# VectorE's Newton step, projection and a square placed elsewhere in the group; GpSimd's splits cut into pieces

### Which function is being tuned?

```python
def _hyperbolic_project(x, curvature):
    sqrt_c = jnp.sqrt(jnp.maximum(jnp.abs(curvature), EPS))
    norm = jnp.linalg.norm(x, axis=-1, keepdims=True)
    scaled_norm = sqrt_c * norm
    return x * (jnp.tanh(scaled_norm) / (scaled_norm + EPS))

def _hyperbolic_distance(q, k, curvature):
    q_norm2 = jnp.sum(q * q, axis=-1, keepdims=True)
    k_norm2_t = jnp.swapaxes(jnp.sum(k * k, axis=-1, keepdims=True), -2, -1)
    dist2 = q_norm2 + k_norm2_t - 2.0 * jnp.einsum('bhld,bhsd->bhls', q, k)
    denom = jnp.maximum((1.0 - q_norm2) * (1.0 - k_norm2_t), EPS)
    return jnp.arccosh(jnp.maximum(1.0 + 2.0 * dist2 / denom, 1.0 + EPS)) / (sqrt_c + EPS)
...
q, k, v = (_hyperbolic_project(t, curvature) for t in (q, k, v))
q = q * jax.nn.sigmoid(radial_weights)[None]
attn = jax.nn.softmax(-_hyperbolic_distance(q, k, curvature) / math.sqrt(HEAD_DIM), axis=-1)
out = jnp.einsum('bhls,bhsd->bhld', attn, v)
```

### What does the change do?

In `body` of VectorE `norm_newton` goes ahead of the first `head_u`; `project_to_ball` goes from the head of the step to behind that `head_u`, followed by the square of y_hat, which was GpSimd's; one `sum_squares` of g = 3 goes ahead of an `add_bias`. On GpSimd the splits of a batch go from the end of step g = 1 to step g = 2, where they begin when the products of that step's heads are done and are cut into four pieces between additions.

```diff
@@ -1022,16 +1022,10 @@
                 ysq = YSQ[:].rearrange("p (h d) -> p h d", d=2 * HD)
                 nc.gpsimd.tensor_tensor(ysq, YP[:, :, t, :], YP[:, :, t, :], ALU.mult).then_inc(S["ysq_ready"], 1)
 
-            def square_yhat(b):
-                need(pool, "yhat_ready", b + 1, alone=True)
-                need(pool, "scal_ready", b, alone=True)
-                nc.gpsimd.tensor_tensor(YH2[:], YH[:], YH[:], ALU.mult).then_inc(S["yhsq_ready"], 1)
-
-            def split_rows(b, before):
-
-                qk = row_slots(b)
+            def split_highs(b, before):
+
+                both = row_slots(b).rearrange("p a h m r -> p (a h) m r")
                 yh = YH[:].rearrange("p (a m d) -> p a m d", a=NH, d=HD)
-                both = qk.rearrange("p a h m r -> p (a h) m r")
                 need(pool, "yhat_ready", b + 1, alone=True)
 
                 if before is not None:
@@ -1041,19 +1035,24 @@
                 link(base + 1, "split_chain", nc.gpsimd.tensor_copy(both[:, :, :, 0:8], yh))
                 need(pool, "yhsq_ready", b + 1, alone=True)
                 link(base + 2, "split_chain", nc.gpsimd.tensor_tensor(yh, yh, both[:, :, :, 0:8], ALU.subtract))
-                link(base + 3, "split_chain", nc.gpsimd.tensor_copy(both[:, :, :, 8:16], yh))
-
-            def split_lows(b, spread):
+
+            def split_middles(b):
+
+                both = row_slots(b).rearrange("p a h m r -> p (a h) m r")
+                yh = YH[:].rearrange("p (a m d) -> p a m d", a=NH, d=HD)
+                link(b * 7 + 3, "split_chain", nc.gpsimd.tensor_copy(both[:, :, :, 8:16], yh))
+
+            def split_lows(b, a, spread):
 
                 qk = row_slots(b)
                 rest = YH[:].rearrange("p (a h m d) -> p a h m d", a=2, h=NH // 2, d=HD)
-                for a, c3, ones, twos in ((0, 32, (16, 40), (24,)), (1, 40, (24, 32), (16,))):
-                    nc.gpsimd.tensor_tensor(qk[:, a, :, :, c3:c3 + 8], rest[:, a], qk[:, a, :, :, 8:16], ALU.subtract)
-                    if spread:
-                        for c in ones:
-                            nc.gpsimd.tensor_copy(qk[:, a, :, :, c:c + 8], qk[:, a, :, :, 0:8])
-                        for c in twos:
-                            nc.gpsimd.tensor_copy(qk[:, a, :, :, c:c + 8], qk[:, a, :, :, 8:16])
+                c3, ones, twos = ((32, (16, 40), (24,)), (40, (24, 32), (16,)))[a]
+                nc.gpsimd.tensor_tensor(qk[:, a, :, :, c3:c3 + 8], rest[:, a], qk[:, a, :, :, 8:16], ALU.subtract)
+                if spread:
+                    for c in ones:
+                        nc.gpsimd.tensor_copy(qk[:, a, :, :, c:c + 8], qk[:, a, :, :, 0:8])
+                    for c in twos:
+                        nc.gpsimd.tensor_copy(qk[:, a, :, :, c:c + 8], qk[:, a, :, :, 8:16])
 
             def split_scalars(b):
 
@@ -1101,30 +1100,37 @@
                 pool.wait_ge(S["x_loaded"], 16 * 2 * QT)
                 for k in range(2 * QT):
                     nc.gpsimd.tensor_tensor(XR[:, k, :], XP[:, k, :], BOB[:], ALU.add).then_inc(S["xres_ready"], 1)
-                split_rows(0, None)
-                split_lows(0, False)
+                split_highs(0, None)
+                split_middles(0)
+                split_lows(0, 0, False)
+                split_lows(0, 1, False)
                 split_scalars(0)
 
             def body(pool, i, has, g, pre, proj):
                 b = (i - g) // QT + 1
+                late = g == 2 and pre
+                if late:
+                    need(pool, "u_done", 8 * i + 8, alone=True)
+                    split_highs(b, i - 3 if has(-4) else None)
                 if has(0):
                     add(i, 0)
+                if late:
+                    split_middles(b)
                 if g > 1 and proj:
                     square_y(i + 6, g - 2)
                 if g == 0 and has(-1) and has(7):
                     square_y(i + 7, 3)
+                if late:
+                    split_lows(b, 0, True)
                 if has(0):
                     add(i, 1)
+                if late:
+                    split_lows(b, 1, True)
                 if g > 0 and proj:
                     residual(i + 7)
                 if has(0):
                     add(i, 2)
                     add(i, 3)
-                if g == 1 and pre:
-                    square_yhat(b)
-                    split_rows(b, i - 2 if has(-4) else None)
-                if g == 1 and pre:
-                    split_lows(b, True)
                 if g == 2 and pre:
                     split_scalars(b)
                 if has(0):
@@ -1288,6 +1294,10 @@
                 rv = NR[:, 0, 2 * NH * QT:3 * NH * QT].rearrange("p (h m) -> p h m", h=NH // 2)
                 nc.vector.tensor_tensor(vp, yv, rv.unsqueeze(3).to_broadcast([P, NH // 2, 2 * QT, HD]),
                                         ALU.mult).then_inc(S["vp_ready"], 1)
+
+            def square_yhat(b):
+                dve.wait_ge(S["yhat_ready"], b + 1)
+                nc.vector.tensor_tensor(YH2[:], YH[:], YH[:], ALU.mult).then_inc(S["yhsq_ready"], 1)
 
             def ball_norms(b):
 
@@ -1471,8 +1481,7 @@
                 batch_squares(0)
                 norm_newton(0)
                 project_to_ball(0, None)
-                dve.wait_ge(S["yhat_ready"], 1)
-                nc.vector.tensor_tensor(YH2[:], YH[:], YH[:], ALU.mult).then_inc(S["yhsq_ready"], 1)
+                square_yhat(0)
                 ball_norms(0)
                 dve.wait_ge(S["vp_ready"], 1)
                 batch_squares(1)
@@ -1490,8 +1499,6 @@
 
                 if has(-1):
                     guard(i - 1)
-                if g == 1 and pre:
-                    project_to_ball(b, i - 1 if has(-4) else None)
                 if has(-7):
                     layernorm_ffn(i - 7)
                 if has(-6):
@@ -1500,10 +1507,13 @@
                     front(0)
                 if has(-6):
                     copy_y1_turned(i - 6)
+                if g == 0 and pre:
+                    norm_newton(b)
                 if has(1):
                     head_u(i + 1, 0)
-                if g == 0 and pre:
-                    norm_newton(b)
+                if g == 1 and pre:
+                    project_to_ball(b, i - 1 if has(-4) else None)
+                    square_yhat(b)
                 if g == 2 and pre:
                     ball_norms(b)
                 if has(1):
@@ -1535,6 +1545,8 @@
                     copy_x_turned(last)
                 if has(1):
                     head_v(i + 1, 2)
+                if g == 3 and proj:
+                    sum_squares(i + 7, 2)
                 if g > 0 and proj:
                     add_bias(last, 3 if g == 3 else g - 1, WIDE)
                 if has(-5):
@@ -1543,8 +1555,6 @@
                     head_v(i + 1, 3)
                 if has(-5):
                     stats_a(i - 5)
-                if g == 3 and proj:
-                    sum_squares(i + 7, 2)
                 if g > 0 and proj:
                     sum_squares(last, 3 if g == 3 else g - 1)
```

### Where does the old version spend its time?

The page is one execution under the profiler, slowest core; times in us unless marked ns, Lnnn a source line. Parts: engine busy times, 40 slices in busy tenths (PEclk is TensorE's granted clock), DMA queues, the critical chain, the costliest instruction groups (busy, mean ns, idle before and its releaser), DMA issues. The chain is left out here.

```text
span 1751.1 us, 15155 instructions
## 1 busy us (share of the span) xinstructions
PE 1060.2 (61%) x3638; PEld 469.7 (27%) x3638; DVE 1338.1 (76%) x2227; ACT 1148.4 (66%) x876; POOL 495.0 (28%) x467
## 2 busy tenths in 40 slices
PE   2244546546655655555665565465506988979897
PEld 1001102222222222222221222223304454453534
DVE  5897788799878979979889887653585868869621
ACT  1488979998977978987898788985202323333231
POOL 3132231233214213313222211100262553624400
PEclk8555666667655666665766576567756999999999
DMA  1778987897867876987688687862000000000000
GB/s 41 171 141 173 195 165 162 164 193 154 176 147 149 179 154 143 191 174 153 140 180 172 148 166 163 177 141 86 1 0 1 1 0 13 0 0 12 0 12 13
DMA packets 107077, 194.83 MB, mean 111 GB/s; under 512 B 74080, under 2 KB 85088, under 8 KB 86496
## 3 DMA queue, kind: packets, MB, share of 16 engines
q0 software_dynamic: 18432, 134.23, 37.7%
q1 hardware_dynamic: 88544, 59.55, 15.0%
HBM read 40.39 MB, written 2.36 MB: 24 GB/s over the span
## 5 line engine op out<-in xcount | busy, mean ns | idle before, releaser
L1343 DVE SCALAR_TENSOR_TENSOR u<-scores,u 128x1024 f32<-128x1024 f32 x256 | 301.3, 1219 | 50.0 <-PE scores L448 43.7
L448 PE MATMUL scores<-op_qk 64*128 64x512 bf16 x512 | 197.3, 507 | 158.4 <-DVE u L1343 147.7
L1324 DVE TENSOR_SCALAR u<-recip_q_bc,recip_k 128x512 f32<-128x512 f32 x512 | 253.5, 556 | 40.4 <-DMA v<-u 22.7
L806 ACT ACTIVATE w<-v 128x2048 f32<-128x2048 f32 x128 | 234.2, 1898 | 40.2 <-PE bc_pv L460 39.3
L812 ACT ACTIVATE w<-w,curvature_sb 128x2048 f32<-128x2048 f32 x128 | 245.8, 1990 | 0.4
L1075 POOL DMA_DIRECT2D v<-u x128 | 115.6, 948 | 403.2 <-ACT u L787 347.4
L681 PE MATMUL scores<-u,qk_rows 128*128 128x512 f32 x512 | 221.9, 595 | 0.5 <-DVE u L1641 0.5
L460 PE MATMUL bc_pv<-w,v_group 128*9 128x512 f32 x1024 | 215.6, 694 | 1.2 <-ACT w L812 0.9
L1352 DVE SCALAR_TENSOR_TENSOR v<-u 128x2048 f32<-128x2048 f32 x64 | 146.0, 2285 | 0.2
L681 PEld LDWEIGHTS scores<-u,qk_rows 128*128 128x128 f32 x512 | 97.9, 191 | 124.9 <-issue 122.7
L785 ACT ACTIVATE v<-u 128x2048 f32<-128x2048 f32 x64 | 121.7, 1902 | 11.2 <-DVE u L1343 10.7
(11 more groups left out here) (269 smaller groups left out, 1918.8 us busy)
## 6 DMA issues: line engine op xcount, KB each, us to landing
v<-u POOLq DMA_DIRECT2D x128, 1024.0 KB, 10.3
recip_q_bc<-recip_q_rows SPq DMA_DIRECT2D x32, 1024.0 KB, 5.3
op_qk<-qk_rows SPq DMA_TRANSPOSE x128, 4.9
qk_rows<-in_h SPq DMA_DIRECT2D x2, 1024.0 KB
out_x<-x_res SPq DMA_DIRECT2D x8, 256.0 KB, 2.2
x_in<-in_x SPq DMA_DIRECT2D x24, 64.0 KB, 2.9
qk_rows<-in_w SPq DMA_DIRECT2D x3, 256.0 KB
u<-in_x SPq DMA_DIRECT2D x8, 64.0 KB, 2.1
```

The source lines that it names most:

```text
L448: ins = nc.tensor.matmul(SC[half][:, c, :], OP[64 * e:64 * e + 64, p, 1, kt * P:(kt + 1) * P], OP[64 * e:64 * e + 64, p, 0, :], start=True ...
L806: nc.scalar.activation(W[:, j, :], V[:, j, :], ACT.Ln, bias=0.0 if j in TWO_ROOTS else 1.0, scale=1.0 if j in TWO_ROOTS else 2.0).then_inc ...
L1324: ins = nc.vector.tensor_scalar(U[:, j, kt * SEQ:(kt + 1) * SEQ], RAS[:, j, :], rb, 1.0 / EPS, ALU.mult, ALU.min)
L1343: nc.vector.scalar_tensor_tensor(u, SC[half][:].rearrange("p a b -> p (a b)"), 0.0, u, ALU.max, ALU.mult).then_inc(S["u_done"], 1)
```

### How fast was the old version?

| what | value |
|---|---|
| median of 3 runs | 1748.27 us (1747.17 to 1750.64) |
| the profiled execution's own time, and its span | 1752.94 us, 1751.1 us |
| busy in the span: VectorE (DVE), ScalarE (ACT), TensorE (PE), GpSimd (POOL) | 76%, 66%, 61%, 28% |
| one batch, 643 to 785 us (142 us): DVE, ACT, PE, POOL busy | 124.65, 122.34, 82.23, 40.16 us |
| the same batch: granted TensorE clock, DMA share | 0.66, 0.78 |
| y_hat<-layer_turns,norms, 128x1024, L1280 on DVE, mean | 1.24 us |
| y_hat_sq<-y_hat, 128x1024, L1028 on POOL, mean | 2.14 us |

### What happened to the run time?

Change in run time: +0.75%.

| | median | range | ratio to before, 95% interval |
|---|---|---|---|
| before | 1748.27 us | 1742.09 to 1750.64 (5 runs) | |
| changed | 1761.28 us | 1760.28 to 1761.84 (5 runs) | 1.0075 [1.0061, 1.0090] |

A forecast was written before the change was run, and what follows sets the result against it. It took VectorE in its second group as the bound, ScalarE close behind. Second group gains 6 - 4 - 1.2, with idle 0.9 about 1.7 us; tail costs 3.5, fourth group saves 1: net +0.8 a batch, +5 over seven, 1753 us (1727 to 1772).

The forecast's parts named there:

- 4 us for the order: Second group's start: about 4 us of idle VectorE a batch, from the moved projection and from Newton ahead of the first products.
- Contention in the second group: Scalings and layer norm tile slowed by GpSimd's splits: about 6 us a batch of contention, put down as a gain.
- 6 - 3.5 - 1.2: VectorE, per batch: 6 us contention gained, about 3.5 us back from the splits' tail, 1.2 us added by y_hat's square.
- The projection no longer fills a wait: Second group's start: moved behind the first products, the projection no longer fills VectorE's wait for ScalarE's layer norm root.
- Newton ahead of the first products: First group: Newton's 2.7 us delays TensorE's weighing, so ScalarE's logarithms and the layer norm root come up to 2.7 us later.
- The tail of the splits: Late splits' tail still meets the layer norm and first scaling: about 3.5 us back, later additions start some microseconds late.
- 13 us of splits: GpSimd's split work, 13 us, started when the last products are done, 10 us before the next layer norm.
- The fourth group's 1 us: Fourth group: the earlier sum of squares saves about 1 us.

### Why the direction was right and the size too small

The prediction was 1753 us, slower by 5; the changed kernel took 1761.28 us, slower by 13.0 (ratio 1.0075 [1.0061, 1.0090]). The main cause is VectorE's new order. With Newton and the projection back in their old places, and all of GpSimd's late splits left in, the kernel took 1747.38 us, the time of before (ratio 1.0000 [0.9987, 1.0012]), so the late splits alone don't make the loss. Under the new order they add to it: with the order kept and the splits back in the second group the kernel was 5.0 us behind before at the end of the loop (VectorE's square included), where the changed kernel was 11.1 us behind. (That kernel still took 1769.97 us in all, because a late load stalled its sixth batch; why it came late was not found.)

The direction came out right partly by luck, as two terms missed in opposite ways. Without its 4 us for the order the prediction's sum gains 3.2 us a batch, 22 us over seven; with the order put back nothing was gained. The order was charged those 4 us a batch; putting it back was worth 13.9 us (13.1 by the ratios to before), 1.9 to 2.0 us a batch.

**Contention in the second group.** The prediction had about 6 us a batch vanish there. The scalings of u at the group's start fell from 4.32 to 1.67 us and the layer norm's tile from 1.61 to 0.34 us. Right for these rows, but the kernel didn't keep the gain. With the order put back VectorE's busy time is 1330.3 us, 7.8 us less than before (1338.1), or 1.1 us a batch, near the prediction's 6 - 3.5 - 1.2; its waits for additions grew by 8.8 us (22.7 to 31.5), which took that up.

**The projection no longer fills a wait.** The prediction had about 4 us of idle VectorE at the second group's start. The trace has 2.7 to 3.1 us in the batches of the loop and 4.9 us in the sixth; with the projection and the square alone put back the idle time is gone and the kernel took 1755.90 us, 5.4 us less (4.9 by the ratios), or 0.7 to 0.8 us a batch. Right in kind. But the prediction put up to 2.7 us of the idle time down to Newton, and that step failed: with Newton alone put back the idle time was 3.08 us as in the changed kernel. What widened it from the 1.5 us that the old place filled (670.3 to 671.8) was not tried. Nor was the root the only gate: with ScalarE taking the second group's two layer norm roots earlier much of the wait went over to the additions, 49.6 us where it was 39.5, and the kernel took 1759.27 us. The projection needs of ScalarE only the tanh of the group before; without it VectorE reaches one gate of ScalarE's chain or the next too early.

**Newton ahead of the first products.** The prediction saw that the weighing and ScalarE's logarithms come up to 2.7 us later, but charged it, at up to 2.7 us a batch, only as idle time before the root. The cost was real, but smaller and on another path: with Newton alone put back the kernel took 1752.60 us, 8.7 us less (6.6 by the ratios), or 0.9 to 1.2 us a batch, and that idle time stayed. ScalarE's waits for the weighing fell from 100.4 to 74.7 us; its earlier tanh had given back only 9.6 us of that (21.8 to 12.2 us of waiting for the norms), and its shorter wait for v 8.1 us (19.5 to 11.4).

**The tail of the splits.** The prediction had about 3.5 us come back in the third group, and additions "some microseconds late" at no price. The scalings there took 4.79 us where they took 1.67, 3.1 us more, and one product of v 3.37 us instead of 2.29. The first addition was issued 5.5 us after its root, where it was 0.6 us before, and VectorE's waits for additions rose from 22.7 to 39.5 us. With the order put back they are 31.5 us, and with the projection and the square alone put back 30.7 us: so 8.8 us, 1.3 us a batch, go with the late splits, and the other 8 us with the projection's new place. Left unpriced, the late additions are the missing term; with the old order these costs of the late splits and the contention that they saved came out even, as the ratio of 1.0000 shows. (The prediction's 13 us of splits holds the square too, which VectorE took over: from 676.25 to 687.94 us, without it, they are 11.7 us.)

That contention also has a shape that the prediction did not use. The Trainium skill, SBUF — State Buffer, section Who interferes with whom, says that a VectorE instruction with two SBUF inputs contends with a GpSimd instruction that reads SBUF. The trace agrees: where GpSimd's subtraction took 4.15 us (2.19 us in the mean before), the product of v that began beside it, which has u as both inputs, took 3.37 us, while the one that had begun 0.14 us ahead of it took its usual 2.29 us; so the stretch between the last products and the next scalings is not free of it.

**The fourth group's 1 us.** It did not come: VectorE's waits for the squares of y were 8.9 us before and 9.2 us after, only moved in part to the third group, where GpSimd's splits now delay one square by 1.14 us.

**Where the time shows.** ScalarE's busy time is the same in all these kernels (1148.4 to 1150.9 us), and the sum of its waits follows the spans: 146.8 us of waits and a span of 1751.1 us before, 155.0 and 1760.0 with the change, 141.7 and 1747.4 with the order back, 160.8 and 1767.9 with the splits back, 148.0 and 1754.5 with Newton back, 147.8 and 1752.6 with the projection back, 150.5 and 1757.5 with the early roots. This is bookkeeping, as an engine of unchanged busy time idles as much longer as the span grows: it tells where the time shows and not what caused it. What was not separated is how much of the longer wait for the weighing is a later start and how much a slower TensorE. The same 3638 matmuls were busy for 1060.2 us before, 1073.2 us with the change and 1056.0 us with the order back, the weighing's alone for 215.6, 221.2 and 215.8 us. One group's weighing took 5.34 us in a stretch with a granted clock of 1.00 (648 to 654 us, before) and 7.09 us in one of 0.73 (653 to 660 us, changed kernel).

### What carries over to other kernels?

Work whose inputs are ready is worth most where the engine would wait for another one; moving it "behind the first products" frees the critical chain only if nothing waits at the old place. When an engine's instruction is delayed, follow what it releases to the end (first products, scores, weighing, logarithms) and price it there, and price late DMA issues too. Taking one gate away shows little when the next one stands 1 or 2 us behind it. And compare how far two kernels are at the same points of the program, as their totals can be set by a stall somewhere else.

### What did the runs show beyond that?

The second to fourth passes of the loop, three batches, took 441.0 to 441.4 us together in all five kernels made from the changed one, though their orders differ; they took 437.1 us before and 444.5 us with the change (from one fourth group's end to that of three passes later, by VectorE's timeline). Most of what the order gives back lies in the batches around: with the order back, 4.3 us ahead of the loop and 5.0 us in the sixth batch, of which some 2 us are lost again behind it. What ties the passes to one length was not found.

At the start of each pass of the loop VectorE stands still for about 6 us with nothing that it waits for in the profile (2.95 and 3.40 us on "issue" in the pass shown), before the change as after it (2.67 and 3.31 us in the pass that begins at 779 us).
